# Scores of the next pair ahead of the contexts on TensorE, and a VectorE subtraction moved behind another one

### Which function is being tuned?

```python
q = jnp.einsum('bsd,hpd->bhsp', x, q_w) + q_b
k = jnp.einsum('bsd,hpd->bhsp', x, k_w) + k_b
v = jnp.einsum('bsd,hpd->bhsp', x, v_w) + v_b
scores = jnp.einsum('bhqp,bhkp->bhqk', q, k) / jnp.sqrt(jnp.float32(P))
attn = jax.nn.softmax(scores, axis=2)
ctx = jnp.einsum('bhqk,bhkp->bqhp', attn, v)
concat = ctx.reshape(ctx.shape[0], ctx.shape[1], H * P)
out = concat @ l_w.T + l_b
...
h = h + attention(layernorm(h))
h = h + experts(layernorm(h))
```

### What does the change do?

In PE's unit the scores of `m + 1` are issued before the contexts of `m - 1`. In DVE's unit the low part of the contexts of `m - 1` is subtracted after the maximum and subtraction for unit `m + 1`, instead of before the scaling of the values of `m`. ACT's order stays, and so do all semaphores and buffers.

```diff
@@ DVE, unit(m)
-                if m >= 1:
-                    low_ctx(Step((m - 1) // UNITS), (m - 1) % UNITS)
                 weigh_values(st, u)
                 if m + 1 < ALL:
                     take_max(Step((m + 1) // UNITS), (m + 1) % UNITS)
+                if m >= 1:
+                    low_ctx(Step((m - 1) // UNITS), (m - 1) % UNITS)
@@ PE, unit(m)
                 turn_values(m)
+                if m + 1 < ALL:
+                    score(m + 1)
                 if m >= 1:
                     context(Step((m - 1) // UNITS), (m - 1) % UNITS)
-                if m + 1 < ALL:
-                    score(m + 1)
```

### What does the profiler show before the change?

The page is one execution under the profiler, slowest core; times in us unless marked ns, Lnnn a source line. Parts: engine busy times, 40 slices in busy tenths (PEclk is TensorE's granted clock), DMA queues, the critical chain, the costliest instruction groups (busy, mean ns, idle before and its releaser), DMA issues.

```text
span 679.9 us, 16684 instructions
## 1 busy us (share of the span) xinstructions
PE 656.5 (97%) x6464; PEld 624.4 (92%) x6464; DVE 503.0 (74%) x1160; ACT 311.5 (46%) x686; POOL 249.3 (37%) x332
## 2 busy tenths in 40 slices
PE   8899999999999999999999988999999999999994
PEld 6788899999998999999999988999999999999994
DVE  6968877988987888888896985775757484757561
ACT  4564445545445454454554464543525252625330
POOL 8864010220401203102023346563545545354513
PEclk9899999999999999999999999999999999999998
DMA  8841000000000000000000322645344334343202
GB/s 276 260 102 34 1 2 19 8 16 16 19 19 1 20 19 20 18 2 19 19 18 16 108 66 53 182 119 136 97 90 115 80 103 96 100 93 93 31 9 23
DMA packets 33550, 42.83 MB, mean 63 GB/s; under 512 B 7607, under 2 KB 27097, under 8 KB 33487
## 3 DMA queue, kind: packets, MB, share of 16 engines
q1 hardware_dynamic: 20031, 27.72, 13.0%
q0 software_dynamic: 11280, 11.59, 9.6%
q10 hardware_dynamic: 2176, 2.64, 1.3%
HBM read 32.77 MB, written 10.25 MB: 63 GB/s over the span
## 4 chain that ended last, share of the span: by engine, by line
PE 69%; DVE 16%; issue 4%; DMA 3%; SPq 3%; POOL 2%; ACT 2%; POOLq 0%; DVEq 0%
PE pair L1735 11%; PE pair L1736 11%; PE pair L1737 11%; PE lone L1735 7%; PE lone L1737 6%; PE lone L1736 6%; PE pair L1849 4%; PE ct_ps L1859 4%; PE vt_ps L1836 3%; SPq L501 2%; PE lone L2064 2%; DVE vals L1271 2%; DVE zsum L1261 2%; DVE top L1252 2%; DVE expo L1255 2%
## 5 line engine op out<-in xcount | busy, mean ns | idle before, releaser
L898 POOL DMA_INDIRECT out<-yrow,held x48 | 75.1, 1566 | 98.2 <-DVE yrow L1687 89.9
L1135 ACT ACTIVATE act_f<-pair 128x384 f32<-128x384 f32 (+1 forms) x120 | 48.7, 455 | 73.8 <-PE pair L1737 73.8
L1735 PE MATMUL pair<-xe_hi,fc_hi 128*128 128x384 f32 (+1 forms) x256 | 82.0, 320 | 0.0
L1736 PE MATMUL pair<-xe_lo,fc_hi 128*128 128x384 f32 (+1 forms) x256 | 81.7, 319 | 0.0
L1737 PE MATMUL pair<-xe_hi,fc_lo 128*128 128x384 f32 (+1 forms) x256 | 81.6, 319 | 0.0
L968 ACT ACTIVATE expo<-expo 69x552 f32<-69x552 f32 x64 | 42.5, 664 | 59.2 <-DVE expo L1255 58.5
L954 ACT ACTIVATE qkv<-pair,bq_sb 128x276 f32<-128x276 f32 x97 | 47.2, 486 | 33.0 <-PE pair L1737 32.6
L954 ACT ACTIVATE qkv<-lone,bq_sb 128x276 f32<-128x276 f32 x95 | 46.1, 485 | 33.6 <-PE lone L1737 33.4
L879 POOL DMA_INDIRECT held<-token_rows,found_ix x45 | 53.4, 1186 | 21.7 <-issue 12.4
L1735 PE MATMUL pair<-xT_hi,wq_hi 128*128 128x276 f32 x194 | 59.8, 308 | 0.0
L1735 PE MATMUL lone<-xT_hi,wq_hi 128*128 128x276 f32 x190 | 58.5, 308 | 0.4 <-DVE z_row L1197 0.4
(11 more groups left out here) (298 smaller groups left out, 1986.8 us busy)
## 6 DMA issues: line engine op xcount, KB each, us to landing
raw_fc<-c_fc SPq DMA_DIRECT2D x8, 1024.0 KB, 5.8
raw_pj<-c_proj SPq DMA_DIRECT2D x8, 1024.0 KB, 6.2
raw<-w_qkv SPq DMA_DIRECT2D x6, 512.0 KB, 10.5
out<-h SPq DMA_DIRECT2D x8, 276.0 KB
token_rows<-sent POOLq DMA_DIRECT2D x7, 285.7 KB, 7.2
raw<-patches SPq DMA_DIRECT2D x3, 384.0 KB, 4.8
raw<-patches ACTq DMA_DIRECT2D x3, 384.0 KB, 7.3
raw<-w_l ACTq DMA_DIRECT2D x1, 1024.0 KB, 7.6
```

The source lines that it names most:

```text
L898: pool.indirect_dma_start(out, bass.IndirectOffsetOnAxis(ap=xg[p][0:n, t, D:D + 1].bitcast(U32), axis=0), yrow[p][0:n, t, :], None, bounds ...
L1135: gelu = act.activation(act_f[f % 2][:, a:b], pair[f % 2][:, h, 0:b - a], ACT.Gelu)
L1735: pe.matmul(dst, l_hi, r_hi, start=(first and n == 0), stop=False)
L1736: pe.matmul(dst, l_hi, r_lo, start=False, stop=False)
```

### What were the times without the change?

| what | value |
|---|---|
| median of three runs | 678.22 us (678.21 to 679.4) |
| the profiled execution | 681.78 us, its span 679.9 us |
| PE busy over the span | 656.5 us (97%) |
| DVE / ACT / POOL busy | 503.0 / 311.5 / 249.3 us |
| stretch 130 to 390 us, attention: PE busy | 258.00 us |
| same stretch: DVE / ACT busy | 218.86 / 124.82 us |
| same stretch: granted PE clock | 1.00 |
| 90 to 410 us: DVE waited for ACT's context copy | 22.5 us in 16 waits, longest 3.0 |
| 90 to 410 us: DVE waited for ACT's xT_hi | 12.8 us in 6 waits, longest 2.2 |

### Did it help?

Change in run time: +2.3%.

The changed kernel took 695.88 us (median of four runs, 690.51 to 697.71) against 678.63 us of the kernel before on the same chip (678.21 to 679.4): a ratio of 1.0227, 95% interval 1.0188 to 1.0266. It is slower, by 17.3 us at the medians.

A forecast was written before the change was run, and what follows sets the result against it. PE was taken as the attention stage's limit. Losses of 7 x 1.0 + 7 x 0.3 = 9 us, less DVE's catching up and about 2 us won in the last units, left 6 to 7: 684.5 us, between 678.5 and 691.

The forecast's parts named there:

- two reasons: Attention stage: contexts behind the scores cost PE 1.0 us a group; the projection's wait in unit 0 costs 0.3, seven times each.
- PE is the limit and little can be won by waking it earlier: Attention stage: PE was busy 258 of the 260 us between 130 and 390 us, so earlier waking wins little.
- The wait for xT_hi grows by 0.65 us: Unit 5: ACT copies the later context before xT_hi, so the 2.14 us wait ahead of DVE's xT_lo grows about 0.65 us.
- One low context leaves DVE's way (0.3 us net): DVE's chain from xT_lo to the subtraction: one low context fewer, 0.3 us net, so the subtraction ends 0.35 us later.
- The contexts, now behind the wait, cost PE another 0.65 us: Contexts that stood ahead of PE's wait for that subtraction now follow it: another 0.65 us, together 1.0 a group.
- Unit 0, the projection waiting for the low context: Unit 0: output projection waits for the last low context, 0.6 us a group, partly hidden; 0.3 taken, seven times.
- Seven groups alike: Both costs, 1.0 us and 0.3 us a group, are counted in seven groups: 9 us.
- The last units win 2 us from earlier scores: End of the attention stage: the last units, without projections to fill PE, win about 2 us from earlier scores.

### Why was the prediction wrong?

The prediction said 684.5 us (678.5 to 691), slower for two reasons; the kernel took 695.88 us against 678.63. The direction and where the waits would appear were right. The loss, 17.3 us at the medians and 13.2 between the traces, was forecast at 6 to 7: two terms of the sum failed, the time that DVE would save and a win at the end of the stage.

The main cause of the measured outcome is one chain on DVE, fed late. In unit 5 of each group ACT copies the next group's xT_hi only behind the context copy, and with the scores in front the contexts come 0.65 us later. DVE's following work, up to the subtraction in unit 7, has no slack, and PE waits for it with nothing left to put into the wait, since the contexts now stand behind it. That makes units 5, 6 and 7 longer by 0.47, 0.45 and 0.35 us. Unit 0 of the next group is longer by 0.45 us because the output projection there waits for the low context, which now comes last. Three changes to the changed kernel show it. With PE's old order in units 5 to 7, and DVE's old order in unit 0, unit 5 was back at its old length (-0.03). With both old orders in units 5 to 7, and DVE's in unit 0, units 5 to 7 were back within 0.01 us. With xT_hi copied ahead of the context copy and all else as changed, units 5 to 7 went from +1.27 to -0.24 us and the kernel took 683.89 us against 681.43 before, a ratio of 1.0051 in place of 1.0227; this feeds DVE 0.83 us earlier than even the kernel before did, so a part of its win may be one of its own.

Point by point:

- PE is the limit and little can be won by waking it earlier: right. In units 1 to 3 the new order changed nothing (0.01 us in three units).
- The wait for xT_hi grows by 0.65 us: right. xT_lo began 2.66 us into unit 5 for 2.01.
- One low context leaves DVE's way (0.3 us net), so that the subtraction which the scores of unit 7 wait for comes only 0.35 us later: this step failed. It came 0.64 us later (258.74 - 248.35 = 10.39 us from the start of unit 5 before, 267.04 - 256.01 = 11.03 after). From xT_lo to that subtraction DVE had two low contexts before and has one now, so one did leave the way, but the stretch took 8.37 us (267.04 - 258.67) for 8.38 (258.74 - 250.36). DVE's rows in the kernel before:

```profile
252.32 0.20 DVE L1263 RECIPROCAL zinv<-zsum 69x8 f32<-69x8 f32 x1
252.44 0.39 DVE L1277 TENSOR_TENSOR ctx<-ct_ps,ctx 128x276 fp32r<-128x276 f32 x1
252.75 0.67 DVE L1271 TENSOR_TENSOR vals<-vt_ps,zinv 69x512 f32<-69x512 f32 x1
...
254.10 0.73 DVE L1255 TENSOR_TENSOR expo<-pair,top 69x552 f32<-69x552 f32 x1
```

The low context lay between the reciprocal and the scaling that reads it. With it the scaling began 0.43 us behind the reciprocal's start, without it 0.24 (260.87 - 260.63): its going saved 0.19 us, not 0.3. In its new place it takes 0.35 us to the next start. So two departures saved 0.38 us and the one that came back cost 0.35. From subtraction to subtraction the loop even grew, from 4.64 us (258.74 - 254.10) to 4.81 (267.04 - 262.23).
- The contexts, now behind the wait, cost PE another 0.65 us: right in size, 0.64 (263.75 - 263.10). With the 0.64 above it makes the 1.27 us of units 5 to 7, forecast 1.0: over seven groups 1.9 us of the shortfall.
- Unit 0, the projection waiting for the low context: forecast 0.6 us, of which the earlier delay was to hide half. The projection began 0.34 us later in its unit (4.58 for 4.24), so the forecast's 0.3 was near. Behind it stand two misses that cancel: the low context's end came 1.1 us behind the start of the subtraction and not 0.8, as the 0.3 us were not saved, and the delay hid 0.65 us (the subtraction began 3.45 us into the unit for 4.10). With its first matmul, which took 0.39 us for 0.29, unit 0 lost 0.45: over seven groups 1.0 us more than forecast. With the low context put in front again in unit 0 alone this fell to 0.01.
- Seven groups alike: near enough. Groups 1 to 6 lost 10.7 us in the trace, some 0.9 of it by half clock in group 5, and group 0 lost 1.6.
- The last units win 2 us from earlier scores: this failed too. The scores of the last unit that makes any started 1.40 us into it in both kernels (386.34 - 384.94 before, 399.60 - 398.20 after), waiting for the subtraction, and the contexts behind them came later. Group 7 lost 1.0 us up to its last unit and 0.3 more up to the experts' first matmul (15.37 us behind the start of the last unit for 15.08). So the end is 3.3 us worse than forecast. Behind that the traces gain 1.0 us back, and there the kernel before had a granted clock of 0.83 between 420 and 430 us while the changed kernel, 14 us later, had 1.00.

```profile
386.34 0.72 PE L1849 MATMUL pair<-qkv 64*69 64x69 f32 x16
```

```profile
399.60 0.72 PE L1849 MATMUL pair<-qkv 64*69 64x69 f32 x16 [0.78 <-DVE expo L1255]
```

- The medians lie 17.3 us apart and the traces 13.2. The two executions that were profiled explain 3.9 of the 4.1 between: the one of the kernel before took 3.2 us more than its median, the one of the changed kernel 0.7 less. Executions of the changed kernel spread over 7 us (690.51 to 697.71), those of the kernel before on another chip over 6 (677.07 to 683.47). What sets single executions apart was not found.

What the prediction did not see and what the trace of the whole change hides: the contexts' tile, which exists once. With DVE's move alone the kernel took 694.14 us against 679.13; the contexts then waited until DVE had read the ones before them, and unit 6 lost 0.64 us. With PE's move alone it took 701.56 us; DVE then waited longer for the later context copy in unit 2, and unit 4 lost 0.84 us too. Both totals hold some 3 us more in group 0 than the change has, 2 to 3 of them in a unit with a stretch of half clock. Each half of the change takes away a wait that the other half makes, and together they cost less (1.72 us a group) than PE's part by itself (2.21), if more than DVE's (1.42). None of the three wins anything.

### What carries over to other kernels?

A wait is cheap while the waiting engine has other work in front of it. Before moving a block of work behind a wait, look up how late that wait's releaser comes in each unit of the cycle: here units 1 to 4 lost nothing and units 5, 6, 7 and 0 lost 1.72 us together. And ask what else is queued behind the moved block: ACT's context copy stood in front of the copy that fed the tightest stretch, and putting that copy first took back most of the loss (1.51 of 1.72 us a group).

### What did the runs show of the hardware?

DVE's subtraction of wq_lo (L1450, 128x512) took 0.68 us, but in some runs 1.66 or 2.27, in group 0. Timeline of the run with DVE's part alone, and then of PE's part alone:

```profile
67.32 1.96 POOL L637 TENSOR_TENSOR held<-held,pos_sb 92x768 f32<-92x768 f32 x1 [6.07 <-DMA held<-z_row]
67.57 2.27 DVE L1450 TENSOR_TENSOR wq_lo<-raw,wq_hi 128x512 fp32r<-128x512 f32 x1
```

```profile
66.52 0.68 DVE L1450 TENSOR_TENSOR wq_lo<-raw,wq_hi 128x512 fp32r<-128x512 f32 x1
66.85 2.05 POOL L637 TENSOR_TENSOR held<-held,pos_sb 92x768 f32<-92x768 f32 x1 [6.28 <-DMA held<-z_row]
```

Where POOL's addition had begun 0.25 us earlier, DVE ended 0.56 us after POOL's end (69.84 against 69.28); where DVE had begun first, it took its 0.68 us. The same holds for all eight traces: in four of the seven with a moved order POOL had begun first and DVE ended 0.54 to 0.56 us behind it, which made the subtraction 1.6 us longer in three and 1.0 in one; in the other three, the whole change among them, and in the kernel before DVE had begun first and took 0.68 us. The Trainium skill, page "SBUF — State Buffer", section "Who interferes with whom", says that a DVE instruction with two SBUF inputs contends with a GpSimd instruction that reads SBUF; the traces agree (0.68 us against 2.27). What this cost the whole kernel was not measured.

A stretch of half clock is partly given back. Windows of the changed kernel: unit 6 of group 4, then units 6 and 7 of group 5 (us, busy us of PE, PEld, DVE, ACT, POOL, granted clock, DMA):

```profile
261.70:266.78 5.08, 4.30 (x54) 3.95 (x55) 4.67 (x14) 2.42 (x5) 0.00 (x0) 1.00 0.00 0
307.15:313.76 6.61, 5.83 (x55) 5.48 (x56) 6.13 (x18) 2.86 (x6) 0.00 (x0) 0.74 0.00 0
313.76:318.31 4.55, 4.55 (x65) 4.23 (x64) 4.07 (x11) 2.63 (x7) 2.72 (x8) 1.00 0.01 4
```

At a granted clock of 0.74 of full speed over the unit (part of it at 1.2 in place of 2.4 GHz), unit 6 took 1.53 us longer than the same unit a group earlier. DVE caught up meanwhile, and unit 7 took 4.55 us where it had taken 5.14 (266.78 to 271.92) a group earlier, with PE busy throughout.
